# Short products behind the wake products, and a state-space tail, norm and router worked by tile, in an eight-core macaron block

**Trace summary.** The page is one execution under the profiler, slowest core; times in us unless marked ns, Lnnn a source line. Parts: engine busy times, 40 slices in busy tenths (PEclk is TensorE's granted clock), DMA queues, the critical chain, the costliest instruction groups (busy, mean ns, idle before and its releaser), DMA issues.

```text
span 99.6 us, 1973 instructions; the slowest of 8 cores (97.2 to 99.6 us)
## 1 busy us (share of the span) xinstructions
PE 92.3 (93%) x688; PEld 86.5 (87%) x688; DVE 75.2 (75%) x263; ACT 65.1 (65%) x141; POOL 9.1 (9%) x24
## 2 busy tenths in 40 slices
PE   5899999999999999999998999999999988989680
PEld 5778899999999999889987999999999977977470
DVE  6624974949599789877875995788799888874872
ACT  3462768558636854767728888677777828867860
POOL 2000000019000000019800000000000000030000
PEclk9999999999999999999999999999999999999998
DMA  2889999992000000000000000085000000000001
GB/s 55 143 237 325 339 319 332 330 336 95 0 3 0 7 0 0 0 0 0 7 0 0 3 0 0 3 220 155 0 0 0 7 0 0 0 0 0 0 3 53
DMA packets 2905, 7.40 MB, mean 74 GB/s; under 512 B 328, under 2 KB 976, under 8 KB 2768
## 3 DMA queue, kind: packets, MB, share of 16 engines
q1 hardware_dynamic: 2608, 6.96, 22.3%
q10 hardware_dynamic: 288, 0.33, 1.7%
HBM read 7.15 MB, written 0.14 MB: 73 GB/s over the span
## 4 chain that ended last, share of the span: by engine, by line
PE 81%; DVE 9%; DMA 3%; ACT 3%; issue 2%; DVEq 0%; ACTq 0%
PE y L1117 15%; PE z L1050 8%; PE z L1052 8%; PE z L1051 8%; PE y L1037 5%; PE z L1058 5%; DMA x_res<-x 3%; PE y L1050 2%; PE y L1051 2%; PE y L1052 2%; PE SA L1073 2%; PE y L1213 2%; PE z L1148 1%; DVE xh L569 1%; PE z L1281 1%
## 5 line engine op out<-in xcount | busy, mean ns | idle before, releaser
L428 ACT ACTIVATE hidden<-z,early_params 128x256 f32<-128x256 f32 x72 | 30.0, 471 | 15.6 <-PE z L1052 12.8
L1050 PE MATMUL z<-xT_hi,w_hi 128*128 128x256 f32 x64 | 19.2, 300 | 0.0
L1052 PE MATMUL z<-xT_hi,w_lo 128*128 128x256 f32 x64 | 18.0, 281 | 0.0
L1051 PE MATMUL z<-xT_lo,w_hi 128*128 128x256 f32 x64 | 18.0, 281 | 0.0
L1117 PE MATMUL y<-w_raw,hidden 128*128 128x128 f32 x136 | 16.5, 275 | 0.0
L1117 PEld LDWEIGHTS y<-w_raw,hidden 128*128 128x128 f32 x136 | 15.9, 192 | 0.1
L1050 PEld LDWEIGHTS z<-xT_hi,w_hi 128*128 128x128 f32 x64 | 12.1, 189 | 0.2 <-issue 0.2
L1051 PEld LDWEIGHTS z<-xT_lo,w_hi 128*128 128x128 f32 x64 | 12.1, 189 | 0.1
L1052 PEld LDWEIGHTS z<-xT_hi,w_lo 128*128 128x128 f32 x64 | 12.1, 188 | 0.0
L778 DVE TENSOR_TENSOR h_lo<-hidden,h_hi 128x512 fp32r<-128x512 f32 x14 | 9.7, 689 | 2.1 <-ACT h_hi L457 1.7
L695 DVE TENSOR_TENSOR w_lo<-w_raw,w_hi 128x512 fp32r<-128x512 f32 x9 | 7.5, 833 | 0.3
(11 more groups left out here) (267 smaller groups left out, 191.9 us busy)
## 6 DMA issues: line engine op xcount, KB each, us to landing
w_raw<-w SPq DMA_DIRECT2D x6, 512.0 KB, 10.4
side_params<-side SPq DMA_DIRECT2D x1, 1285.0 KB, 14.8
w_raw<-w SPq DMA_DIRECT2D x5, 256.0 KB, 6.5
w_bc<-w_rows SPq DMA_DIRECT2D x1, 512.0 KB, 4.5
w_bc<-w_rows SPq DMA_DIRECT2D x1, 384.0 KB, 5.4
w_raw<-w ACTq DMA_DIRECT2D x1, 256.0 KB, 4.9
out<-x_res SPq DMA_DIRECT2D x2, 64.0 KB, 1.5
x_res<-x ACTq DMA_DIRECT2D x1, 64.0 KB, 2.8
```

Source lines behind the costliest of these rows:

```text
L428: last = act.activation(h_of(q, i + n2), z[j % Z_BANKS][:, n2 * TOK:(n2 + 1) * TOK], ACT.Silu, bias=bias1(q, i + n2))
L1050: pe.matmul(dst, hi, m_hi, start=start, stop=False)
L1051: pe.matmul(dst, hi, m_lo, start=False, stop=False)
L1052: return pe.matmul(dst, lo, m_hi, start=False, stop=stop)
```

**Old kernel.**

| | us |
|---|---|
| median of 3 runs (lowest to highest) | 101.47 (101.38 to 101.70) |
| time of the profiled execution | 101.4 |
| span of that execution, slowest core (core 4) | 99.6 |
| PE, DVE, ACT busy in it | 92.3, 75.2, 65.1 |
| PE share of the chain that ended last | 81% |

**Task.**

```python
x = x + 0.5 * _L0_ffn_ref(_layernorm(x), ...)   # first mixture
x = x + _L0_attn_ref(_layernorm(x), ...)        # state space
x = x + 0.5 * _L0_ffn_ref(_layernorm(x), ...)   # second mixture, same weights
x = x + 0.5 * _L1_ffn_ref(_layernorm(x), ...)   # channel mixing
x = x + _L1_attn_ref(_layernorm(x), ...)        # splats
x = x + 0.5 * _L1_ffn_ref(_layernorm(x), ...)   # channel mixing

# _L0_ffn_ref: router relu(x@Wr1+br1)@Wr2 -> top 2 of 8; shared expert + weighted experts
out = silu(xf @ Ws1 + bs1) @ Ws2 + bs2
for e in range(E):
    h = silu(xf @ We1[e] + be1[e]) @ We2[e] + be2[e]
    out = out + w_e[:, None] * h

# _L0_attn_ref: the tail of the state space
delta = softplus(x_act @ W_xp @ W_dt + b_dt)
dA = exp(delta * A)
dBx = delta * Bm * x_act
h = a * h + bx                                  # scan over the tokens
out_ssm = Cm * hs + x_act * D_skip
return (out_ssm * silu(z)) @ W_out + x
```

**Change tried.** At the start three short fp32r products stand behind the wake products in place of one. In the state space the sum for delta, the decay, the drive and the scan go by tile; the second scan starts from the last column of the first. The statistics and moments of the second mixture's norm follow each tile's residual add, and its deviation, reciprocal and normalisation go by tile. The router product of the second mixture becomes two of 128 tokens, each behind its own tile's copy. The clock-keeping products are 8 for 12 ("h") and 13 for 17 ("m").

```diff
--- before.py
+++ after.py
@@ -244,6 +244,7 @@
         ln_bn, ln_stats, ln_sd, ln_rstd, ln_xh, ln_T = (
             sem(n) for n in ("ln_bn", "ln_stats", "ln_sd", "ln_rstd", "ln_xh", "ln_T"))
         head_sd, head_rstd = sem("head_sd"), sem("head_rstd")
+        mix_sd, mix_rstd = sem("mix_sd"), sem("mix_rstd")
         tail_sd, tail_rstd = sem("tail_sd"), sem("tail_rstd")
 
         xT_copied, xT_hi_made, xT_split = sem("xT_copied"), sem("xT_hi_made"), sem("xT_split")
@@ -480,8 +481,9 @@
                 act.activation(a_l[:, :], a_l[:, :], ACT.Exp, bias=sp_("b_dt")).then_inc(a_exp, 1)
                 act.wait_ge(a_exp, 1)
                 act.activation(a_l[:, :], a_l[:, :], ACT.Ln, bias=1.0).then_inc(a_ln, 1)
-                act.wait_ge(a_delta, 1)
-                act.activation(a_dA[:, :], a_dl[:, :], ACT.Exp, scale=sp_("A")).then_inc(a_decay, 1)
+                for t in range(TILES):
+                    act.wait_ge(a_delta, t + 1)
+                    act.activation(tile(a_dA, t), tile(a_dl, t), ACT.Exp, scale=sp_("A")).then_inc(a_decay, 1)
 
                 act.activation(inv_rows[:, :], sp_("logs_rows"), ACT.Exp, scale=-2.0).then_inc(inv_made, 1)
 
@@ -520,7 +522,9 @@
             act.preload_act_table_set(SQRT)
             state_space()
             act.preload_act_table_set(SQRT)
-            deviation(LN_MIX[1])
+            for t in range(TILES):
+                act.wait_ge(ln_stats, TILES * LN_MIX[1] + t + 1)
+                act.activation(sd[:, t:t + 1], mv[:, t, 1:2], ACT.Sqrt, bias=eps_col[:, :]).then_inc(mix_sd, 1)
             mixture_second()
             tail_deviations(LN_R[0], EXP_TANH)
             channel_mixing(0)
@@ -833,7 +837,6 @@
                 tail_normed(n)
 
             def mixture_second():
-                norm(LN_MIX[1])
                 turned_split(1)
                 router_hidden(1)
                 for j in range(PAIRS):
@@ -909,20 +912,43 @@
                 dve.wait_ge(a_gate, TILES)
                 dve.tensor_tensor(a_cg[:, :], y[1][:, 0:TOK], a_sz[:, :], ALU.mult).then_inc(a_side, 1)
                 dve.wait_ge(a_ln, 1)
-                dve.tensor_tensor(a_dl[:, :], a_relu[:, :], a_l[:, :], ALU.add).then_inc(a_delta, 1)
+                for t in range(TILES):
+                    dve.tensor_tensor(tile(a_dl, t), tile(a_relu, t), tile(a_l, t), ALU.add).then_inc(a_delta, 1)
                 dve.wait_ge(a_side, 2)
-                dve.wait_ge(a_delta, 1)
-                dve.tensor_tensor(a_dB[:, :], a_Bx[:, :], a_dl[:, :], ALU.mult).then_inc(a_drive, 1)
-                dve.wait_ge(a_drive, 1)
-                dve.wait_ge(a_decay, 1)
-                dve.tensor_tensor_scan(a_h[:, :], a_dA[:, :], a_dB[:, :], 0.0, ALU.mult, ALU.add).then_inc(a_scan, 1)
-                dve.wait_ge(a_scan, 1)
-                for t in range(TILES):
+                for t in range(TILES):
+                    dve.wait_ge(a_delta, t + 1)
+                    dve.tensor_tensor(tile(a_dB, t), tile(a_Bx, t), tile(a_dl, t), ALU.mult).then_inc(a_drive, 1)
+
+                def scanned(t):
+
+                    dve.wait_ge(a_drive, t + 1)
+                    dve.wait_ge(a_decay, t + 1)
+                    if t:
+                        dve.wait_ge(a_scan, t)
+                    dve.tensor_tensor_scan(tile(a_h, t), tile(a_dA, t), tile(a_dB, t),
+                                           a_h[:, t * P - 1:t * P] if t else 0.0, ALU.mult, ALU.add).then_inc(a_scan, 1)
+
+                def read_out(t):
+                    dve.wait_ge(a_scan, t + 1)
                     dve.tensor_tensor(tile(a_hC, t), tile(a_h, t), tile(a_cg, t), ALU.mult).then_inc(a_hC_made, 1)
+
+                scanned(0)
+                read_out(0)
+                scanned(1)
+                read_out(1)
                 dve.wait_ge(a_res, TILES)
                 for t, b in enumerate((SF, SA)):
                     dve.wait_ge(a_out_mm, t + 1)
                     dve.tensor_tensor(tile(x, t), b[:, 0:P], tile(x, t), ALU.add).then_inc(x_done, 1)
+                    tile_statistics(LN_MIX[1], t)
+                    tile_moments(LN_MIX[1], t)
+                for t in range(TILES):
+                    dve.wait_ge(mix_sd, t + 1)
+                    dve.reciprocal(rstd[:, t:t + 1], sd[:, t:t + 1]).then_inc(mix_rstd, 1)
+                    dve.wait_ge(mix_rstd, t + 1)
+                    dve.wait_ge(ln_stats, TILES * LN_MIX[1] + t + 1)
+                    dve.tensor_scalar(tile(xh, t), tile(x, t), mv[:, t, 0:1], rstd[:, t:t + 1], ALU.subtract, ALU.mult)\
+                        .then_inc(ln_xh, 1)
 
             def channel_mixing(o):
 
@@ -1072,6 +1098,13 @@
                 pe.wait_ge(xT_copied, TILES * (f + 1))
                 pe.matmul(SA[:, 0:TOK], wide_wr1, xT[:, :], start=True, stop=True).then_inc(router_mm, 1)
 
+            def router_by_tile(f):
+
+                for t in range(TILES):
+                    pe.wait_ge(xT_copied, TILES * f + t + 1)
+                    last = pe.matmul(SA[:, t * P:(t + 1) * P], wide_wr1, tile(xT, t), start=True, stop=True)
+                last.then_inc(router_mm, 1)
+
             def logits(f):
                 pe.wait_ge(router_relu, f + 1)
                 if f:
@@ -1150,7 +1183,7 @@
 
             def mixture_second():
                 turn(LN_MIX[1], (xh_T_act, xh_T_dve))
-                router(1)
+                router_by_tile(1)
 
                 def first(j):
                     if j == 0:
@@ -1362,7 +1395,7 @@
 
 
 
-WARM = {"a": (0, 3), "n": 2, "r": (9, 12), "l": 11, "c": 11, "h": 12, "m": 17, "start": 7, "late": 1, "x": 2}
+WARM = {"a": (0, 3), "n": 2, "r": (9, 12), "l": 11, "c": 11, "h": 8, "m": 13, "start": 7, "late": 3, "x": 2}
```

**Effect.** New time over old: 0.9861, so faster.

| | before | changed |
|---|---|---|
| median of 42 executions, us | 101.47 | 101.26 |
| lowest, highest | 100.94, 102.65 | 99.34, 101.57 |
| executions under 100 us | 0 | 3 |

The median moved by 0.2 us (101.26 / 101.47 = 0.998). Between the fast executions alone, those within 1.5% of the fastest of the same kernel, the ratio is 0.9861 (0.9833 to 0.9889), which sets the five lowest of the changed kernel (99.34 to 100.70 us) against 38 of before and so tells of the rare good case.

The account below looks back on a forecast made before the run. The prediction took the path to the end to run through TensorE at both places: 1.0 us (start) + 0.2 (middle) = 1.2 us at full effect; likeliest 100.4 us, range 99.6 to 101.4, other side 101.8.

Parts of the forecast that it names:

- main term: Start of the kernel: two more short products raise TensorE's clock before the expert products, so the last-starting core gains about 1.0 us.
- the middle: Second residual add to second mixture: norm and router by tile, less added VectorE instructions, together 0.2 us.
- a pause ahead of the transposes keeps the clock down: Start, before first transpose: cores pausing 0.24 to 1.00 us stay at 1.2 GHz, with spans about 2 us longer.
- the likeliest case: Whole kernel: 100.4 us, taken because one late core is enough to lose the 1.0 us of the start.
- one late core loses it all: Start, across the eight cores: a single late core is enough to lose the 1.0 us.
- The size of the gain where all cores are quick: First transpose to second layer: core 7, starting last at 5.51 us, gains about 1.0 us (6.9 us against 5.9).
- the norm by tile: Second mixture's norm: moments and reciprocals of the tiles overlap, about 0.2 us less.
- the router: Second mixture's router product, split by tile: 0.1 us less.
- more VectorE instructions: State space: splitting its steps adds VectorE instructions and may push the second residual add back by 0.1 us.
- The clock-keeping products: TensorE queue: dropping some only shortens a queue TensorE leaves about when its operand comes; no gain was counted.

**Why the prediction was right in direction and wrong in its main term.**

**Where the time went.** The device time is that of the slowest of eight cores, and the spans of the cores fall into two groups some 2 us apart. On a quick core (97.3 us in the changed kernel) TensorE rises from 1.2 to 2.4 GHz before its first expert products; on nearly every late core (99.3 us) it does so only after 9 us. The median of the kernel fell by 0.2 us, from 101.47 to 101.26 us. The work by tile in the middle gives as much on every core, quick or late: from the sum for delta in the state space to the first expert product of the second mixture it is 6.42 to 6.44 us on all eight cores before and 6.23 or 6.24 on all eight cores of the changed kernel. With the middle alone changed it is 6.23 or 6.24 us too, and the median spans of the quick and the late cores fell by 0.25 us (97.55 to 97.3) and 0.3 us (99.4 to 99.1). With the three short fp32r products alone, it is still 6.42 or 6.43 us at the full clock and the medians stayed (97.55 and 97.6, 99.4 and 99.4).

The short products did something else: they made fewer cores late. On one chip 48 of 88 core spans were late with one short product and 11 of 48 with three and the new middle, while on another the middle alone left the share where it was (25 of 48 late, before 48 of 88). Over all that is on record, 121 of 224 core spans were late with one short product (0.54) and 125 of 456 with three (0.27), 352 of these from the executions of the result. If cores were late independently, 0.73 to the power of 8 = 0.08 of the executions would have none late; 4 of 57 had none. So the usual execution still has a late core, and what is added is a rare execution that is 1.7 us or more shorter (99.34, 99.62, 99.77 us).

Fewer late cores should also have brought the usual execution down a little. In the changed kernel's own executions the median is 101.03 us with one late core and 101.42 with four or five, as the slowest of five late cores ends later than a single one. How many cores were late in the 42 executions before is not on record but for one (five), so how much of this is in the 0.2 us stays open; the 0.19 us of the middle leaves little room for it.

**The step that failed: a pause ahead of the transposes keeps the clock down.** The prediction read this from eight cores of one execution, where those with a pause of up to 0.09 us were quick and those with 0.24 us or more were late, and took it for the cause. It expected that two more short products, by closing the pause on most cores, would bring about 1.0 us in the likeliest case. Other executions break the rule both ways: with one short product and the tiled middle, a core with no pause was late (first four expert products 1.91 us), and four cores with 0.43 to 0.71 us were quick (1.03 to 1.10 us). With eight short products, which close the pause on all eight cores of the trace, 14 of 64 core spans were still late. What moves the share is how much and what TensorE runs in the first microseconds: 0.54 of the cores were late with one short product, 0.27 with three, 0.22 with eight, 0.10 (5 of 48) with one more fp32 wake product in place of the two added short ones, and 0 of 40 with four more wake products. That wake products do more than short ones of the same length is shown only across two chips (14 of 64 against 0 of 40, beside a kernel before with 48 of 88 late on each); on one chip it is 5 against 11 of 48, which could be chance. Why a particular core falls into one group stays open.

There is a second way to be late. With the three short products alone, one core had its clock up within them (0.57 us together), then stood idle for 0.92 us and again for 0.30, and its granted clock fell back to 1.2 GHz from 7.5 to 11 us; its span was 99.8 us at a mean granted clock of 0.982. Two more core spans of the record, one with three short products and one of the kernel before, have such a mean (0.982 and 0.983) and 99.7 and 99.9 us. Whether the pause plays a part there is not shown.

The Trainium skill, "TensorE: Matmul & The Clock Gate", Part 1, states that the chip's own counting behind the clock doesn't restart with a kernel, so that the moment of the rise differs from run to run. The run with eight short products is in keeping with that: two cores have the same products from 1.04 us on, one with the four expert products at 1.03 us, the other at 1.91 us. The page puts the difference at 0.5 us either way; here the rise came anywhere from 4.1 to 7.2 us or from 9.0 to 10.4 us, and the measurement decides.

**The step that was weighed wrongly: one late core loses it all.** The prediction said so, and then took as the likeliest case 100.4 us, most of the gain. Seen as chances per core, the case in which some core stays late is by far the larger: even at a share of 0.27, 92 executions in 100 have at least one late core. The predicted 100.4 us lies between the two cases, where no execution is: three stood under 100 us, the rest at 100.67 us and above. The measured median lies near the slow end of the range that was given, and it got there by the 0.2 us of the middle, not by the 1.0 us of the start: that it lies inside says nothing for the main term.

**The size of the gain where all cores are quick** was taken too small. The prediction counted from the core whose input x arrived last and found 1.0 us, with 5.9 us from the first transpose to the second layer on a quick core; that is core 0 of the trace before, and cores 1 and 2 needed 5.7 to 5.8. The three executions without a late core took 99.34 to 99.77 us, 1.7 to 2.1 us under the 101.47 of before, some 0.2 of it from the middle. In the changed kernel the two groups of spans are 2.0 us apart (97.3 and 99.3), and a quick core with a late x costs little: core 7 of the profiled execution started its transposes at 5.27 us and its span was 97.6 us, core 6 started at 4.73 us and took 97.1 us.

**The middle was right in sum, not in its parts.** Predicted: 0.2 us from the norm by tile, 0.1 from the router, 0.1 back for more VectorE instructions, together 0.2. On core 4 of the two traces: the norm gave 0.36 us (2.08 to 1.72 from the second residual add to the second normalised tile), the router nothing (1.36 us from there to the first expert product in both), and splitting the sum, drive and scan cost 0.16 (3.00 to 3.16). That is 0.20 together. The other cores have the same parts within 0.02 us. As the trace reads, the router did not pay because its second product waits for the second tile's copy, which ends at 52.13 us, and with its weight loads holds TensorE until about 52.65, while the split of the same tile on VectorE ends at 52.54: both ways end together.

**The clock-keeping products**, whose results nobody reads, were said only to shorten a queue that TensorE leaves about when its operand comes. That held for the operands of before. With the tiled order the first output product's operand is there at 48.17 us and the eight products end at 48.2; four more, at 0.12 us each, would have held it by some 0.5 us. This is worked out from the trace and was not run by itself.

**What to carry to other kernels.**

A time set by the slowest of several cores keeps its usual value when a bad start is made rarer, but for a few tenths, unless the bad start becomes so rare that all cores escape it together: count late cores over many executions, not one profile, before pricing a cure. A pattern across eight cores of one execution is a guess; the same groups in executions of other variants tell quickly whether it holds. And price a cure that costs every core a fixed delay against the certainty it buys: on the chip where nearly all cores ran at a granted clock of 0.84, four more wake products cost a quick core 0.75 us and took the median from 110.54 us, that of the changed kernel beside it, to 109.53. At the full clock this was not run.

**What the runs showed of the hardware.**

- TensorE's rise from 1.2 to 2.4 GHz came either at 4.1 to 7.2 us from the first instruction or at 9.0 to 10.4 us, by the clock records of 60 core traces. The mean granted clock is 0.994 to 1.000 on cores of both kinds, so it does not tell them apart; the durations do: four products of 256 columns at 1.03 or 1.91 us, three short ones at 0.61 or 0.88 us.
- An early rise can be lost again: on one core the granted clock stood at half from 7.5 to 11 us, after idle stretches of 0.92 and 0.30 us.
- Early work on TensorE isn't equal, as far as these runs go: fp32 wake products left fewer cores late than fp32r products of 128 columns that keep it busy as long (0 of 40 against 14 of 64, on two chips; 5 against 11 of 48 on one, which could be chance).
- The lower mean granted clock of 0.84 in the experiments fell on neighbouring pairs of cores, not on whole dies. With three short products and the old middle, the profiled execution had these cores:

```profile
core 0: 106.9 us, clock 0.836
core 1: 107.0 us, clock 0.837
core 2: 97.4 us, clock 0.999
core 3: 99.8 us, clock 0.982
```

The Trainium skill, "TensorE: Matmul & The Clock Gate", Part 1 (the peak-current limiter), states a limit of 13/16 for the whole die. The level agrees: the granted clock of core 0 is 0.81 from 14 us to its end. The reach does not: core 2 of the same die kept 1.00 and core 3 was at half only from 7.5 to 11 us, and the measurement decides.
